# The expert choice of a routed stage: chain tiles in PSUM, prefix sum by TensorE, weight rests shared with VectorE

### Which function is being tuned?

```python
def _gate(x, w_gate):
    scores = jax.nn.sigmoid(x @ w_gate.T)              # [2048, 16]
    sv = scores.reshape(T, G, E // G)                  # 4 groups of 4
    group_scores = jax.lax.top_k(sv, 2)[0].sum(-1)
    top_groups = jax.lax.top_k(group_scores, TOPK_G)[1]
    ...
    masked = jnp.where(allowed[:, :, None], sv, -jnp.inf).reshape(T, E)
    _, idx = jax.lax.top_k(masked, TOPK)               # 4 experts
    w = jnp.take_along_axis(scores, idx, axis=1)
    w = w / (w.sum(-1, keepdims=True) + 1e-06) * ROUTE_SCALE
    return (w, idx)

def _swiglu(x, w1, w3, w2):
    return jax.nn.silu(x @ w1.T) * (x @ w3.T) @ w2.T
```

### Which lines change?

The scratch tiles of the chain (`few`, `ratio`, `order`) lie in PSUM instead of SBUF. The prefix sum over the 16 experts is made on TensorE: the totals come as a column on 16 partitions, the blocks needed are rounded there, and one matmul adds the start places to PLACES, another gives the block ends. The expert of each block is found with one comparison and reduction on a column and turned by a matmul. ScalarE copies the counts ahead of all weight copies. The normalisation of the weights stands behind the chunks. GpSimd makes the rests of experts 0 to 4 alone; VectorE makes those of 5 to 15, at the start of `run_blocks`, and TensorE waits for them before its first product. The comparison of all 80 blocks with all ends at that place is gone.

```diff
@@ -863,6 +863,9 @@
             take_y(NB - 1)
 
 
+POOL_RESTS = 5
+
+
 class Choice:
 
 
@@ -872,11 +875,9 @@
         self.w = sb("weights", [P, T, E1])
         self.place = sb("place", [P, T, E1])
         self.top = sb("places_in_order", [P, T, 8])
-        self.end = sb("block_ends", [P, 2, 2 * E1])
+        self.expert = sb("expert_of_block", [P, SLOTS1], I32)
         self.slots = sb("routed_slots", [P, T * TOP], mybir.dt.uint32)
         self.tokens = sb("tokens", [P, SLOTS1], mybir.dt.uint32)
-        self.first4 = self.top[:, :, 0:TOP]
-        self.ends = self.end[:, 0, E1:2 * E1]
 
 
 def choose_experts(net, xT, rows, w, wg, rank_row, unit, unit_upper, chosen, rows_x, rows_stored):
@@ -885,7 +886,6 @@
     GR = 4
     CH = 16
     CHUNKS = T * TOP // CH
-    UNITS = list(range(E1))
     with ExitStack() as ctx:
         sb = lambda name, shape, dt=F32: net.sb(ctx, name, shape, dt)
         sem = lambda name: net.sem(ctx, f"choose_{name}")
@@ -897,21 +897,26 @@
         every, ones = sb("chosen_bf16", [P, T, E1], BF16), sb("ones_bf16", [P, 1], BF16)
         tri, tri_t = sb("tri_bf16", [P, P], BF16), sb("tri_tiles_bf16", [P, 2, T * E1], BF16)
         same, counts = sb("same_bf16", [P, 2, E1], BF16), sb("counts_bf16", [P, 2, P], BF16)
-        need = sb("blocks_needed", [P, E1])
+        after, expert = sb("block_after", [P, E1]), sb("block_expert", [P, 1])
+        need, starts = sb("blocks_needed", [E1, P], BF16), sb("start_tiles", [E1, T, E1], BF16)
         count = sb("count_f16", [P, P, CH], F16)
         token = sb("token_f16", [P, T, TOP], F16)
-        ratio = sb("place_ratio", [P, T, TOP])
         block_of, row_of = sb("block_of", [P, T * TOP], F16), sb("row_of", [P, T * TOP], F16)
         at_row = sb("at_row", [P, 2, P, CH], F16)
         coded = sb("coded_block", [P, 2, SLOTS1, CH], F16)
         logits_done, scT_ready, sc_turned, consts_ready, tables_ready, every_ready = (
             sem(n) for n in ("logits", "scT", "sc_turned", "consts", "tables", "every"))
-        counted, counts_ready, placed, row_ready, coded_ready, consumed, tokens_made = (
-            sem(n) for n in ("counted", "counts", "placed", "row", "coded", "consumed", "tokens"))
+        counted, counts_ready, placed, coded_ready, consumed, expert_found, expert_turned, totals_made, need_ready = (
+            sem(n) for n in ("counted", "counts", "placed", "coded", "consumed", "expert_found", "expert_turned",
+                             "totals", "need"))
         unit_copied, vec = sem("unit_copied"), sem("vec")
         block = ctx.enter_context(nc.Block())
         ps = net.ps
-        LOGITS, SCORES, PLACES, COUNTS, TOKENS = 0, 1, 2, 3, 4
+        LOGITS, SCORES, PLACES, COUNTS, TOKENS, CHAIN, ORDER = 0, 1, 2, 3, 4, 5, 6
+        chain = ps[:, CHAIN, :]
+        few, ratio = chain[0:E1, 0:2], chain[:, P:P + T * TOP].rearrange("p (t k) -> p t k", k=TOP)
+        order = ps[:, ORDER, 0:T * 8].rearrange("p (t k) -> p t k", k=8)
+        first4 = order[:, :, 0:TOP]
 
         @block.sync
         def _(sp):
@@ -934,12 +939,19 @@
             pe.matmul(ps[:, PLACES, 0:T * E1], tri[:], flat, start=True, stop=False, skip_group_check=True)
             pe.wait_ge(counts_ready, 1)
             for h in range(2):
-                pe.matmul(ps[:, COUNTS, E1:2 * E1], counts[:, h], same[:, h], start=h == 0, stop=h == 1,
+                ins = pe.matmul(ps[0:E1, COUNTS, 2:3], same[:, h], counts[:, h, 0:1], start=h == 0, stop=h == 1,
+                                skip_group_check=True)
+            ins.then_inc(totals_made, 1)
+            for h in range(2):
+                pe.matmul(ps[:, PLACES, 0:T * E1], counts[:, h], tri_t[:, h], start=False, stop=False,
                           skip_group_check=True)
-            for h in range(2):
-                ins = pe.matmul(ps[:, PLACES, 0:T * E1], counts[:, h], tri_t[:, h], start=False, stop=h == 1,
-                                skip_group_check=True)
-            ins.then_inc(placed, 1)
+            pe.wait_ge(need_ready, 1)
+            pe.matmul(ps[:, PLACES, 0:T * E1], need[:], starts[:], start=False, stop=True, skip_group_check=True)
+            pe.matmul(ps[:, COUNTS, E1:2 * E1], need[:], tri[0:E1, 1:E1 + 1], start=True, stop=True,
+                      skip_group_check=True).then_inc(placed, 1)
+            pe.wait_ge(expert_found, 1)
+            pe.matmul(ps[0:1, COUNTS, P:P + SLOTS1], expert[:], net.ident[:, 0:SLOTS1], start=True, stop=True,
+                      skip_group_check=True).then_inc(expert_turned, 1)
             for q in range(CHUNKS):
                 pe.wait_ge(coded_ready, q + 1)
                 for i in range(CH):
@@ -956,22 +968,22 @@
             act.wait_ge(w.first, 16)
             act.copy(tri[:], w("tri"))
             act.copy(tri_t[:], w("tri_t"))
+            act.activation(starts[:], w("tri")[0:E1, 0:E1].unsqueeze(1).broadcast_to([E1, T, E1]), ACT.Copy,
+                           scale=float(P))
             act.copy(same[:], w("same")).then_inc(consts_ready, 1)
             act.wait_ge(logits_done, 1)
             act.activation(scT[:], ps[:, LOGITS, :], ACT.Sigmoid).then_inc(scT_ready, 1)
             act.copy(count[:], spread(w("count"), CH))
             act.copy(token[:], spread(w("token"), TOP)).then_inc(tables_ready, 1)
-            act.wait_ge(w.landed, 16)
-            for n in UNITS[0:6]:
-                unit_up(n)
             act.wait_ge(counted, 1)
             act.copy(counts[:], spread(ps[:, COUNTS, 0:2], P)).then_inc(counts_ready, 1)
-            for n in UNITS[6:]:
+            act.wait_ge(w.landed, 16)
+            for n in range(E1):
                 unit_up(n)
 
         @block.gpsimd
         def _(pool):
-            for n in UNITS:
+            for n in range(POOL_RESTS):
                 pool.wait_ge(unit_copied, n + 1)
                 rest(pool, unit[:, n, :], unit[:, n, :], unit_upper[:, n, :])
 
@@ -1013,7 +1025,6 @@
                 return top[:, :, 3:4].broadcast_to([P, T, E1])
 
             step(v.memset(ones[:], 1.0))
-            step(v.memset(chosen.end[:], 0.0))
             v.wait_ge(sc_turned, 1)
             do(v.tensor_copy(sc[:], by_token(ps[:, SCORES, :])[:, :, 0:E1]))
             sv = sc[:].rearrange("p t (g k) -> p (t g) k", k=E1 // GR)
@@ -1043,31 +1054,25 @@
             step.settle()
             do(v.tensor_tensor(chosen.w[:], sc[:], chosen.mask[:], ALU.mult))
             do(v.tensor_reduce(tot[:], chosen.w[:], AX.X, ALU.add))
-            do(v.tensor_scalar(tot[:], tot[:], 1e-6, None, ALU.add))
-            do(v.reciprocal(tot[:], tot[:]))
-            do(v.tensor_tensor(chosen.w[:], chosen.w[:], spread(tot[:], E1), ALU.mult))
-
+
+            v.wait_ge(totals_made, 1)
+            do(v.tensor_scalar(few[:, 0:1], ps[0:E1, COUNTS, 2:3], 1.0 / P, (P - 1) / (2.0 * P), ALU.mult, ALU.add))
+            do(v.tensor_scalar(few[:, 1:2], few[:, 0:1], 8388608.0, None, ALU.add))
+            v.tensor_scalar(need[:], few[:, 1:2].broadcast_to([E1, P]), -8388608.0, None, ALU.add)                .then_inc(need_ready, 1)
             v.wait_ge(placed, 1)
-            do(v.tensor_scalar(need[:], ps[:, COUNTS, E1:2 * E1], 1.0 / P, (P - 1) / (2.0 * P), ALU.mult, ALU.add))
-            do(v.tensor_scalar(need[:], need[:], 8388608.0, None, ALU.add))
-            do(v.tensor_scalar(need[:], need[:], -8388608.0, None, ALU.add))
-            last = lambda a, back=0: a[:, E1 - back:2 * E1 - back]
-            do(v.tensor_copy(last(chosen.end[:, 0, :]), need[:]))
-            for n, back in enumerate((1, 2, 4, 8)):
-                a, b = chosen.end[:, n % 2, :], chosen.end[:, (n + 1) % 2, :]
-                do(v.tensor_tensor(last(b), last(a), last(a, back), ALU.add))
-            do(v.tensor_tensor(need[:], chosen.ends, need[:], ALU.subtract))
-            do(v.scalar_tensor_tensor(chosen.place[:], need[:].unsqueeze(1).broadcast_to([P, T, E1]), float(P),
-                                      ps[:, PLACES, 0:T * E1].rearrange("p (t e) -> p t e", e=E1), ALU.mult, ALU.add))
-            do(v.tensor_tensor(chosen.place[:], chosen.place[:], chosen.mask[:], ALU.mult))
+            step(v.tensor_scalar(after[:], ps[:, COUNTS, E1:2 * E1], w("token")[:, 0:1], None, ALU.is_le))
+            do(v.tensor_tensor(chosen.place[:], ps[:, PLACES, 0:T * E1].rearrange("p (t e) -> p t e", e=E1),
+                               chosen.mask[:], ALU.mult))
+            do(v.tensor_reduce(expert[:], after[:], AX.X, ALU.add))
+            v.tensor_scalar(expert[:], expert[:], E1 - 1.0, None, ALU.min).then_inc(expert_found, 1)
             for t in range(T):
-                step(v.max(chosen.top[:, t, :], chosen.place[:, t, :]))
+                step(v.max(order[:, t, :], chosen.place[:, t, :]))
             step.settle()
-            do(v.tensor_scalar(ratio[:], chosen.first4, 1.0 / P, -(P - 1) / (2.0 * P), ALU.mult, ALU.add))
-            do(v.tensor_scalar(ratio[:], ratio[:], 12582912.0, None, ALU.add))
```

(31 more changed lines are left out.)

### Where does the old version spend its time?

The page is one execution under the profiler, slowest core; times in us unless marked ns, Lnnn a source line. Parts: engine busy times, 40 slices in busy tenths (PEclk is TensorE's granted clock), DMA queues, the critical chain, the costliest instruction groups (busy, mean ns, idle before and its releaser), DMA issues. The chain is left out here.

```text
span 2449.5 us, 41249 instructions
## 1 busy us (share of the span) xinstructions
PE 1949.0 (80%) x14289; PEld 1404.1 (57%) x14295; DVE 1652.8 (67%) x3661; ACT 1363.8 (56%) x3117; POOL 1026.3 (42%) x994
## 2 busy tenths in 40 slices
PE   6899999975869998278887788887998887984254
PEld 5344444445756665168765667676877776773122
DVE  6799999954755555654333676765666765659896
ACT  4388888853564554334452446474336565443897
POOL 1233233105543442445373664544545453423554
PEclk9699999997989998679997989898998988987587
DMA  4144444334300000435432000002000001010000
GB/s 112 22 55 51 49 56 50 39 130 177 93 10 1 1 2 1 158 91 155 118 99 110 1 1 2 1 2 97 1 1 1 1 2 39 1 46 16 0 1 35
DMA packets 48345, 111.68 MB, mean 46 GB/s; under 512 B 8976, under 2 KB 34320, under 8 KB 46608
## 3 DMA queue, kind: packets, MB, share of 16 engines
q0 software_dynamic: 17280, 41.27, 10.2%
q1 hardware_dynamic: 30864, 67.79, 8.1%
HBM read 63.35 MB, written 24.64 MB: 36 GB/s over the span
## 5 line engine op out<-in xcount | busy, mean ns | idle before, releaser
L3646 ACT ACTIVATE probs<-psum 128x512 f32<-128x512 f32 (+1 forms) x640 | 344.2, 601 | 100.5 <-PE psum L3570 85.9
L3688 DVE TENSOR_REDUCE max_parts<-psum 128x1 f32<-128x512 f32 x512 | 320.2, 684 | 34.1 <-PE psum L3508 28.3
L3570 PE MATMUL psum<-q_stack,k_stack 50*128 50x512 f32 (+1 forms) x640 | 240.7, 462 | 0.2 <-ACT probs L3646 0.2
L3508 PE MATMUL psum<-k_stack,q_stack 48*128 48x512 f32 x512 | 196.5, 472 | 12.9 <-ACT probs L3646 7.5
L3580 PE MATMUL psum<-probs,v_tok 128*17 128x256 f32 x2560 | 199.2, 393 | 0.2 <-ACT probs L3646 0.2
L3137 POOL TENSOR_TENSOR probs<-probs,row_sum 128x1024 f32<-128x1024 f32 x64 | 121.0, 1893 | 138.3 <-DVE row_sum L3156 138.3
L351 POOL TENSOR_TENSOR weights_rest<-L2f,weights_upper 128x256 fp32r<-128x256 f32 (+1 forms) x144 | 105.1, 757 | 153.7 <-ACT weights_upper L452 153.7
L3508 PEld LDWEIGHTS psum<-k_stack,q_stack 48*128 48x128 f32 x512 | 81.6, 193 | 127.6 <-DVE max_parts L3688 74.9
L3103 ACT ACTIVATE probs<-probs,row_least 128x256 f32<-128x256 f32 x256 | 126.9, 498 | 39.4 <-DVE row_least L3150 39.4
L3271 POOL DMA_DIRECT2D q_stack<-q_parts x56 | 30.5, 545 | 273.5 <-PE psum L3570 273.5
L2533 ACT ACTIVATE L1x<-psum,row_least 128x154 f32<-128x154 f32 x256 | 95.4, 399 | 76.6 <-DVE row_least L2591 76.6
(11 more groups left out here) (612 smaller groups left out, 6445.0 us busy)
## 6 DMA issues: line engine op xcount, KB each, us to landing
routed_y<-norm_turned SPq DMA_DIRECT2D x40, 256.0 KB, 2.3
k_stack<-k_parts POOLq DMA_DIRECT2D x56, 147.2 KB, 4.0
L1f<-in_L1f SPq DMA_DIRECT2D x1, 6912.0 KB, 22.4
L2f<-in_L2f SPq DMA_DIRECT2D x2, 2268.0 KB, 8.6
L1x<-in_L1x SPq DMA_DIRECT2D x1, 4226.0 KB, 14.3
k_stack<-k_parts POOLq DMA_DIRECT2D x56, 73.6 KB, 4.3
L0f<-in_L0f SPq DMA_DIRECT2D x1, 4096.0 KB, 12.5
L2a<-in_L2a SPq DMA_DIRECT2D x2, 2048.0 KB, 12.9
```

The costliest lines, as they stand in the source:

```text
L3508: ins = pe.matmul(out, qs[s][r, a * P:(a + 1) * P].bitcast(F32R), ks[s][r, k * 512:(k + 1) * 512].bitcast(F32R), start=True, stop=True)
L3570: pe.matmul(net.ps[0:m, ST + n % NS, :], ks[s][r, k * P:k * P + m].bitcast(F32R), qs[s][r, :].bitcast(F32R), start=True, stop=True).then_i ...
L3646: act.activation(pb[0:m, n % NPB, (1 - e) * 512:(2 - e) * 512], net.ps[0:m, ST + (2 * n + e) % NS, :], ACT.Exp, scale=HD ** -0.5)\
L3688: ins = v.tensor_reduce(mx3[:, u % 2, a + 4 * e, k:k + 1], src, AX.X, ALU.max)
```

### What were the times without the change?

| | before |
|---|---|
| time, median of 3 | 2446.51 us (2436.92 to 2449.85) |
| the profiled execution | 2451.66 us |
| its span in the profile | 2449.5 us |
| granted TensorE clock, mean | 0.889 |
| PE / DVE / ACT / POOL busy | 80% / 67% / 56% / 42% |

### What did the forecast say?

One VectorE chain between expert choice and block gathers was taken as the bound. 20 us saved there, less say 3 us for slowed gathers, with VectorE's rests nearly hidden, gave net 17 us: 2429 us, range 2419 to 2438.

### What happened to the run time?

The edit saved 0.71% of the run time.

The changed kernel takes 2424.73 us (median of 8 runs, 2419.1 to 2431.17) against 2444.48 us of the kernel before in the same comparison (median of 8). The ratio is 0.9929, with a 95% interval of 0.9909 to 0.9949. The profiled execution takes 2428.25 us with a span of 2426.4 us, 23.1 us less than the span before.

The account below looks back on a forecast made before the run.

Parts of the forecast that it names:

- small operations pinned at about 1.75 us: VectorE's expert-choice chain before the change: small operations take about 1.75 us each, paced by GpSimd's rests of 1.78 us.
- 20 us less: Expert choice, up to the tokens: they stand at about 1033 instead of 1052.9 on the trace's clock.
- the places: Expert-choice chain: counts copied at about 1008.6, then short operations and matmuls give the places at about 1010.9.
- masking, reduction, MAX8 and the ratio operations: Expert-choice chain between places and chunks: these take 4 us or a little more, so chunks start near 1015.5.
- the chunks' waiting: Chunks of the expert choice, 12.5 us before: two or three GpSimd rests are left and cost them 2 to 3 us.
- eleven rests of 0.9 us that nearly hide: Start of the blocks: VectorE's eleven 128x768 rests, 10 us in all, nearly hide before the first up matmul.
- slowed gathers: Start of the blocks: six early gathers slowed beside VectorE operations cost 0.5 to 5 us, say 3.
- The removed expert arithmetic: Start of the blocks: 3.4 us of VectorE work removed, set against 10 us of added rests.
- The feared case: Gathers and VectorE's rests block each other over 10 us, GpSimd's rests still stretch chunks: 2443 us; within 0.5% had 0.15.
- two losses: VectorE's chain in the expert choice loses time in two places: idling for the counts, and slow small operations.
- the 4.9 us of idling for the counts: Expert choice: VectorE idles 4.93 us after the counts matmuls, since ScalarE makes six weight copies ahead of the counts copy.
- the slow operations: Expert choice, up to 1037.3: small VectorE operations take about 1.75 us each, where the like took 0.17 at 1015.17.

### Why was the prediction right, and where its terms were off?

**The main cause.** The kernel is faster (2424.7 against 2444.5 us) mainly because VectorE's serial chain in the expert choice no longer runs beside sixteen back-to-back weight rests on GpSimd. Most operations of VectorE whose operands all lie in SBUF waited for a GpSimd rest to end (the last section names the exceptions). So the same 128x16 subtraction took 1.72 us in the kernel before, beside the rests, and 0.17 us with eleven rests moved, when GpSimd was through (the first line is from the kernel before, the second from that run):

```profile
1026.51 1.72 DVE L1059 TENSOR_TENSOR blocks_needed<-block_ends,blocks_needed 128x16 f32<-128x16 f32 x1
1015.41 0.17 DVE L1062 TENSOR_TENSOR blocks_needed<-block_ends,blocks_needed 128x16 f32<-128x16 f32 x1
```

With eleven rests moved to VectorE and nothing else changed, the stage was 12.6 of the 19.5 us shorter; with everything of the change except that move it was 6.6 us shorter. The two add up to 19.2, so the parts are nearly independent when cut this way. These shares are read from one trace each. In whole times the move alone (2427.6 us, 0.9930 of the kernel before) cannot be told from the whole change (0.9929), and the change without the move took 0.9969.

**Contention between VectorE and GpSimd.** The forecast read it from the kernel before: small operations pinned at about 1.75 us, near the 1.78 us of a rest, while one with a PSUM operand took 0.42. This was right. With the scratch tiles moved back to SBUF, three operations on the same shapes took 1.73 to 1.76 us in place of 0.22 or 0.23; with no rest on GpSimd, three chunk operations fell from 2.83, 2.32 and 2.47 us to 1.22, 0.83 and 0.82. The Trainium skill, page "SBUF — State Buffer", section "Who interferes with whom", states it as a rule: a VectorE instruction with two SBUF inputs contends with a GpSimd instruction that reads SBUF, a copy, cast or tensor_scalar can contend in a mode that uses both ports, whoever comes first holds the shared pair for the whole instruction, and one with at most one SBUF input outside those modes does not contend. The trace agrees: 0.41 us for the PSUM-and-SBUF multiplication and 1.32 us for the sixteen MAX8, both beside GpSimd's rests. The same section says that `tensor_reduce` on trn2 never contends; by that rule the reduction to 128x1 in the changed kernel is free, and the trace agrees with 0.17 us beside a running rest, the same as with no rest on GpSimd.

**The choice of experts.** The forecast was 20 us less, and 20.2 were measured (45.07 to 24.88 us), but two of its terms were off in opposite directions, and that they partly cancelled is luck. It had the chain reach the chunks 7.9 us after the marking of the experts, and it was 6.1: the places were there after 2.9 us where 3.3 were forecast, and masking, reduction, MAX8 and the ratio operations took 3.3 us where the forecast left 4.6. The chunks it put at the 12.5 us of the kernel before plus 2 to 3 us of waiting for the rests left on GpSimd. They took 15.97 us, from the first operation's start to the last one's end, and 11.14 with no rest on GpSimd, so the waiting was 4.8 us. About 1.4 us of it were already in the 12.5, since the first chunk operation of the kernel before met a rest too:

```profile
1037.29 2.32 DVE L1078 TENSOR_TENSOR coded_block<-count_f,block_of 128x1280 f16<-128x1280 f16 x1
```

So the mis-sized term is the chunks' waiting, 3.4 to 4.4 us in effect where 4.8 were measured. It counted waits only for what was left of GpSimd's own 1.78 us rests. The waiting is mutual: GpSimd's five rests took 11.09 us, 2.2 each, and so lasted longer into the chunks.

**The start of the blocks.** The forecast was eleven rests of 0.9 us that nearly hide, and 0.5 to 5 us, say 3, for slowed gathers. The rests took 9.64 / 11 = 0.88 us each, the gathers 1.21 to 1.44 us in place of 0.95, and the first up matmul came 1.8 us later (14.05 against 12.27 us after the block stage began). The removed expert arithmetic, 3.4 us in the forecast, was 3.7 in the trace of the kernel before; the first up matmul did not wait for it there. The sixth gather, for whose rows TensorE waits ahead of its first products, was over 10.46 us after the stage began, 8.65 before: the same 1.8 us. The feared case, in which gathers and rests block each other for more than 10 us, did not come.

**The sum.** A net of 17 us was forecast and 2429 us; the stage gave 19.5 us and the median 2424.7, inside 2419 to 2438. The ratio's interval, 0.9909 to 0.9949, is 12 to 22 us.

**What the forecast didn't see: how little the other parts bring alone.** It told of two losses, the 4.9 us of idling for the counts and the slow operations, as if both came back in full. They don't add. With the counts copied first and nothing else changed, the chain began 4.9 us earlier and the tokens came 0.5 us earlier, as the gained time was spent in more waits: six chunk operations of 2.3 to 2.8 us. In the changed kernel, with the counts copied late, the chain began 5.1 us later and the tokens came 0.3 us later. The PSUM tiles were worth 4.5 us at the first chunk and 1.1 us at the tokens. While GpSimd has a fixed amount of rests to make, an earlier chain only meets more of them. The 6.6 us of the parts outside the move of the rests were not taken apart with all rests on GpSimd; the prefix sum on TensorE, the later normalisation and the dropped expert arithmetic have had no run of their own, so what each brings is not shown.

### What carries over to other kernels?

When small VectorE operations all last as long as one GpSimd instruction, read both timelines side by side: the cure that pays is to take GpSimd's elementwise work out of that stretch to one where VectorE has slack, here under the first six gathers, which were over 8.7 to 10.5 us after the stage began, and only then to shorten the chain. How finely the work is split mattered little here: with all sixteen rests on VectorE the tokens came 4.9 us earlier and the first up matmul 2.4 us later in its stage, and 1.3 us were left at the end of the blocks. An operand in PSUM frees an operation from the wait, but as long as the same GpSimd work must still be met by later SBUF-only operations, it postpones most of the loss. Judge such parts by intervals inside the trace, since 1 to 7 us vanish in single whole times, which scatter by up to 14 us.

### What did the runs show of the hardware?

- The wait is mutual. Beside 128x16 to 128x64 operations a 128x768 rest of GpSimd took 1.78 us on average, and 2.33 us where most of them ran beside the fp16 chunk operations (sixteen in 37.2 us), and there the chunk operations took 7.5 us in place of 2.8 for three.
- Gathers issued by GpSimd took 1.2 (the first) to 1.44 us beside VectorE's two-input subtractions from SBUF, and 0.94 to 1.00 without such operations. With sixteen subtractions in a row the slow gathers were eight, with eleven they were six. This is slower by half, and not a stop until the subtractions end.
- Not everything of VectorE waits: MAX8, RECIPROCAL and a one-column tensor_scalar kept their plain times beside GpSimd's rests, though all of their operands or inputs lay in SBUF.
